# One set of scores per attention head, turned by TensorE after the exponential, instead of two sets of scores

### Which function is being tuned?

```python
# 4 heads of width 16 (the front)
def _L0_ffn_ref(x, ...):
    ...
    scores = jnp.einsum('bhtd,bhsd->bhts', q, k) / jnp.sqrt(jnp.float32(HD))
    scores = jnp.where(causal[None, None], scores, jnp.float32(-1e+30))
    att = jax.nn.softmax(scores, axis=-1)
    y = jnp.einsum('bhts,bhsd->bhtd', att, v)...
    ...
# 8 heads of width 64, keys and values fetched from a table (the back)
def _L1_ffn_ref(x, Wq_pk, pk_keys, Wq, keys_table, values_table, Wo):
    ...
    kv_scores, indices = _pk(x, Wq_pk, pk_keys)
    k = jnp.einsum('bnhk,bnhkd->bnhd', kv_scores, keys_table[ind])
    v = jnp.einsum('bnhk,bnhkd->bnhd', kv_scores, values_table[ind])
    sim = jnp.einsum('bihd,bjhd->bhij', q, k)
    sim = jnp.where(causal, sim, neg)
    attn = jax.nn.softmax(sim, axis=-1)
    out = jnp.einsum('bhij,bjhd->bhid', attn, v)
    ...
```

### What does the change do?

Scores are formed once, queries stationary, for one tile of 128 query rows at a time (the ninth tile is the one last token). VectorE adds the mask, writes the masked scores from PSUM to SBUF and takes the maximum of each row in one instruction; ScalarE takes the exponential in SBUF with the negated maximum as its bias; TensorE turns the exponentials in blocks of 128x128, up to four to a piece; ScalarE copies a piece back to SBUF; then the product with the values runs as before. The scale moves into the copy of the queries. The order on TensorE is: scores of the next tile, then the turns of this tile's pieces, each followed by the value product of the piece before. There is one bank for turned pieces. In the front scores use one bank, in the back two; the middle lane gives up one of its two banks. In the back the queries and keys are loaded twice, side by side, so that after the turn a copy stands on partitions 0 to 63 and one on 64 to 127, and successive chunks use the one and the other; the loads of the next head's queries and keys wait until this head's keys are turned, and the output buffer is no longer doubled. The weights of the merge are changed for both attentions.

```diff
+        TILES = [0, 1, 2, 3, 4, 5, 6, 8, 7]
+        COLS = [min((t + 1) * P, N_TOK) for t in TILES]
+        CHUNKS = [[(a, min(a + 512, w)) for a in range(0, w, 512)] for w in COLS]
+        GROUPED = [[range(j, min(j + 4, t + 1)) for j in range(0, t + 1, 4)] if t < NT - 1 else [range(NT)] for t in TILES]
...
+                self.probs = (arena.take("probs0", [P, 1024]), arena.take("probs1", [P, N_TOK]))
+                self.turned_probs = arena.take("turned_probs", [P, 3, 512])
...
+            R, hd, SB, halves = ln.base, hb.hd, hb.score_banks, hb.halves
+            TURN, OUT = R + SB * 512, R + (SB + 1) * 512
...
+                def score(p):
+                    t, rows = TILES[p], rows_in(p)
+                    for c, (a, b) in enumerate(CHUNKS[p]):
+                        n = first_chunk[p] + c
+                        if n >= SB:
+                            pe.wait_ge(*maxed(n - SB + 1))
+                        r, part = R + n % SB * 512, slice(n % halves * hd, (n % halves + 1) * hd)
+                        nc.tensor.matmul(psum[0:rows, r:r + b - a], qT[part, tile(t)], kT[part, a:b],
+                                         start=True, stop=True).then_inc(*scored.up())
+                def turn(i):
+                    p, js = pieces[i]
+                    pe.wait_ge(*exped(p + 1))
+                    if i >= 1:
+                        pe.wait_ge(*probs_out(i))
+                    probs, rows = hb.probs[p % 2], rows_in(p)
+                    for j in js:
+                        width = min(P, N_TOK - j * P)
+                        o = TURN + j % 4 * P if rows > 1 else TURN + j
+                        last = nc.tensor.transpose(psum[0:width, o:o + rows], probs[0:rows, tile(j)], ident[0:rows, 0:rows])
+                    last.then_inc(*probs_turned.up())
+                def weigh(i):
+                    p, js = pieces[i]
+                    t, rows = TILES[p], rows_in(p)
+                    pe.wait_ge(*probs_out(i + 1))
+                    if p == 4 and js[0] == 0:
+                        pe.wait_ge(*normed(1))
+                    turned_probs = hb.turned_probs[:, i % 3]
+                    c = OUT + (t % 4 if rows > 1 else 4) * (hd + 1)
+                    for j in js:
+                        if rows > 1:
+                            last = nc.tensor.matmul(psum[:, c:c + hd + 1], turned_probs[:, j % 4 * P:(j % 4 + 1) * P], v_of(j),
+                                                    start=(j == 0 and p in (0, 4)), stop=(j == t and p in (3, 8)))
+                        else:
+                            k = min(P, N_TOK - j * P)
+                            last = nc.tensor.matmul(psum[0:1, c:c + hd + 1], turned_probs[0:k, j:j + 1], v_of(j)[0:k],
+                                                    start=False, stop=False)
+                    last.then_inc(*weighed.up())
...
+                score(0)
...
+                for p in range(NT):
+                    if p + 1 < NT:
+                        score(p + 1)
+                    for i in range(first_group[p], first_group[p + 1]):
+                        turn(i)
+                        if i >= 1:
+                            weigh(i - 1)
+                    yield cost(p)
...
+                def exponential(p):
+                    act.wait_ge(*neg_ready(p + 1))
+                    rows, probs = rows_in(p), hb.probs[p % 2]
+                    nc.scalar.activation(probs[0:rows, 0:COLS[p]], probs[0:rows, 0:COLS[p]], ACT.Exp,
+                                         bias=hb.neg_max[0:rows, p:p + 1]).then_inc(*exped.up())
+                def fetch(i):
+                    p, js = pieces[i]
+                    act.wait_ge(*probs_turned(i + 1))
                     if i >= 3:
                         act.wait_ge(*weighed(i - 2))
...
+                    if rows_in(p) > 1:
+                        w = len(js) * P
+                        ins = nc.scalar.copy(hb.turned_probs[:, i % 3, 0:w], psum[:, TURN:TURN + w])
+                    else:
+                        nc.scalar.copy(hb.turned_probs[:, i % 3, 0:NT - 1], psum[:, TURN:TURN + NT - 1])
+                        ins = nc.scalar.copy(hb.turned_probs[0:1, i % 3, NT - 1:NT], psum[0:1, TURN + NT - 1:TURN + NT])
+                    ins.then_inc(*probs_out.up())
+                exponential(0)
...
+                for p in range(NT):
+                    for i in range(first_group[p], first_group[p + 1]):
+                        fetch(i)
+                        if i == first_group[p] and p + 1 < NT:
+                            exponential(p + 1)
...
+                def maxima(p):
+                    rows, t = rows_in(p), TILES[p]
+                    if p >= 2:
+                        dve.wait_ge(*probs_turned(first_group[p - 1]))
+                    for c, (a, b) in enumerate(CHUNKS[p]):
+                        n = first_chunk[p] + c
+                        dve.wait_ge(*scored(n + 1))
+                        r = R + n % SB * 512
+                        if rows > 1 and b == COLS[p]:
+                            mask = strip[:, 512 - (b - a):512]
+                        else:
+                            mask = strip[0:rows, 0:1].broadcast_to([rows, b - a])
+                        nc.vector.tensor_tensor_reduce(
+                            hb.probs[p % 2][0:rows, a:b], psum[0:rows, r:r + b - a], mask, 1.0, LOWEST, ALU.add, ALU.max,
+                            accum_out=hb.part_max[0:rows, p, c:c + 1]).then_inc(*maxed.up())
+                    dve.wait_ge(*maxed(first_chunk[p + 1]))
+                    nc.vector.tensor_reduce(hb.neg_max[0:rows, p:p + 1], hb.part_max[0:rows, p, 0:len(CHUNKS[p])], AX.X,
+                                            ALU.max, negate=True).then_inc(*neg_ready.up())
+                maxima(0)
...
-            hb = HeadBuffers(arena, C, C)
+            hb = HeadBuffers(arena, C, 2, 2)
...
+            def load_keys(sp, h):
+                for r in range(2):
+                    load(sp, h, q_h[:, :, r], dram_q[bass.ds(b, 1), :, h * C:(h + 1) * C].rearrange("a n c -> (a n) c"))
+                    load(sp, h, k_h[:, :, r], dram_kv[bass.ds(b, 1), :, h, 0:C].rearrange("a n d -> (a n) d"))
...
-            hb = HeadBuffers(arena, 16, 32)
+            hb = HeadBuffers(arena, 16, 1, 1)
...
-            yield from paced(4.9, rotary_heads(q_all, k_all, v_all, hb))
+            yield from paced(2.0, rotary_heads(q_all, k_all, v_all, hb))
...
-            yield from paced(4.1, heads(b))
+            yield from paced(1.6, heads(b))
```

More of the change, by code:

```diff
@@ L61, in constants @@
         "c_after": np.where(k > q, NEG, 0.0),
-        "c_afterT": np.where(q > k, NEG, 0.0),
         "c_upto": np.where(q <= k, 1.0, 0.0),
@@ L355, in build @@
         eps = sb("eps", [P, 3])
-        ident_h, after_h, afterT_h = [sb(n, [P, P], BF16)[:] for n in ("ident_h", "after_h", "afterT_h")]
+        strip = sb("strip", [P, 512])
+        loads.append((strip[:, 512 - P:512], io["c_after"]))
         s_rtemp = sb("s_rtemp", [P, 8])
@@ L471, in _ @@
                     nc.vector.reciprocal(s_rtemp[:], s_temp)
-                    for dst, src in ((ident_h, ident), (after_h, after), (afterT_h, afterT)):
-                        nc.vector.tensor_copy(dst, src)
+                    nc.vector.memset(strip[:, 0:512 - P], 0.0)
                     nc.vector.tensor_tensor(r_bias[:], r_b[:, 0:1], r_b[:, 1:2], ALU.add)
@@ L481, in build @@
         back = Lane(nc, "back", 3 * 512, Arena(nc, low + FRONT_BYTES, nc.sbuf_usable_end))
-        mid = Lane(nc, "mid", 6 * 512, None)
-        SIMS, KV = 6 * 512, 7 * 512
+        mid = Lane(nc, "mid", 7 * 512, None)
+        SIMS = 7 * 512
         def turn_tiles(base, src, rows):
@@ L670, in build, with __init__ @@
+        GROUPED = [[range(j, min(j + 4, t + 1)) for j in range(0, t + 1, 4)] if t < NT - 1 else [range(NT)] for t in TILES]
         class HeadBuffers:
-            def __init__(self, arena, hd, k_row):
-                self.hd, self.k_row = hd, k_row
+            def __init__(self, arena, hd, score_banks, halves):
+                self.hd, self.score_banks, self.halves = hd, score_banks, halves
                 self.qT, self.kT = arena.take("qT", [P, NP]), arena.take("kT", [P, NP])
[L676 to L679, removed]
+                self.probs = (arena.take("probs0", [P, 1024]), arena.take("probs1", [P, N_TOK]))
+                self.turned_probs = arena.take("turned_probs", [P, 3, 512])
+                self.part_max, self.neg_max = arena.take("part_max", [P, NT, 3]), arena.take("neg_max", [P, NT])
@@ L690, in attention, with rows_in, cost @@
[L690 to L699, removed]
-            def tile(t):
-                return slice(t * P, (t + 1) * P)
+        def attention(ln, hb, scale, q_of, k_of, v_of, out_of, out_last, new_keys=True, ready=None, out_free=None, sync=None):
+            (q_turned, k_turned, qT_out, kT_out, scored, maxed, neg_ready, exped, probs_turned, probs_out, weighed,
+             summed, normed) = ln.signals(
```

(147 more changed lines are left out.)

60 lines of the change are left out of this document (2 added, 58 removed).

### What did one profiled run look like?

The page is one execution under the profiler, slowest core; times in us unless marked ns, Lnnn a source line. Parts: engine busy times, 40 slices in busy tenths (PEclk is TensorE's granted clock), DMA queues, the critical chain, the costliest instruction groups (busy, mean ns, idle before and its releaser), DMA issues. The chain is left out here.

```text
span 15524.2 us, 132309 instructions
## 1 busy us (share of the span) xinstructions
PE 11671.6 (75%) x38112; PEld 7396.4 (48%) x38112; DVE 9186.3 (59%) x32346; ACT 2351.7 (15%) x3515; POOL 8124.7 (52%) x8204
## 2 busy tenths in 40 slices
PE   6864566988679876899669886798768986665596
PEld 3433333555346543555445553565435654443364
DVE  2156675656765575755856566655756558666413
ACT  0110011111211121111211121111111112100111
POOL 0017774665456553665546554665546655577500
PEclk6565565555755566555765557555665557555555
DMA  0011212211212112221122112111122111222100
GB/s 16 3 31 55 59 54 61 56 54 49 57 48 56 55 40 53 59 56 49 39 60 58 51 50 53 54 53 55 40 56 57 53 50 38 67 69 63 45 14 9
DMA packets 706310, 754.57 MB, mean 49 GB/s; under 512 B 493858, under 2 KB 538883, under 8 KB 705492
## 3 DMA queue, kind: packets, MB, share of 16 engines
q0 software_dynamic: 262400, 537.92, 12.1%
q1 hardware_dynamic: 443126, 207.67, 5.4%
HBM read 654.53 MB, written 90.49 MB: 48 GB/s over the span
## 5 line engine op out<-in xcount | busy, mean ns | idle before, releaser
L1660 POOL DMA_INDIRECT rows<-in_k_table,gidx x8192 | 8115.9, 991 | 6476.6 <-issue 2297.0
L1784 DVE SCALAR_TENSOR_TENSOR acc<-rows,wnow,acc 128x128 f32<-128x128 f32 x7168 | 2060.3, 346 | 665.4 <-DMA rows<-in_k_table,gidx 348.8
L727 PE MATMUL psum<-kT,qT 64*128 64x512 f32 (+7 forms) x1920 | 1380.4, 841 | 155.6 <-DVE part_max L838 155.6
L772 PE MATMUL psum<-qT,kT 65*128 65x512 f32 (+7 forms) x1920 | 1423.9, 844 | 0.6
L838 DVE TENSOR_REDUCE part_max<-psum 128x1 f32<-128x512 f32 (+3 forms) x1152 | 612.6, 553 | 1236.8 <-PE psum L732 728.7
L790 PEld LDWEIGHTS psum<-v_h,probs 128*128 128x128 f32 x4608 | 1086.9, 322 | 403.0 <-issue 326.4
L414 PE MATMUL psum<-front_xT,w 64*85 64x512 f32 (+1 forms) x1536 | 1044.9, 848 | 310.9 <-DVE hid L1297 111.7
L829 ACT ACTIVATE probs<-psum 128x512 f32<-128x512 f32 (+3 forms) x1152 | 563.7, 491 | 3565.3 <-PE psum L772 3283.3
L790 PE MATMUL psum<-v_h,probs 128*128 128x65 f32 x4608 | 1058.6, 397 | 58.2 <-ACT probs L829 35.3
L861 DVE RECIPROCAL r_sum<-psum 128x4 f32<-128x4 f32 x192 | 34.8, 181 | 1418.7 <-PE psum L790 1418.7
L414 PEld LDWEIGHTS psum<-front_xT,w 64*85 64x85 f32 x1536 | 355.7, 251 | 1022.7 <-issue 717.1
(11 more groups left out here) (470 smaller groups left out, 17263.9 us busy)
## 6 DMA issues: line engine op xcount, KB each, us to landing
rows<-in_k_table,gidx POOLq DMA_INDIRECT x8192, 2.5
dram_kv<-kv_tile SPq DMA_DIRECT2D x64, 512.0 KB
dram_qpk<-qpkT SPq DMA_DIRECT2D x32, 576.0 KB
qt<-dram_qpk SPq DMA_DIRECT2D x72, 256.0 KB, 3.9
dram_y<-y_h SPq DMA_DIRECT2D x64, 288.0 KB
y_all<-dram_y SPq DMA_DIRECT2D x8, 2304.0 KB, 10.7
series<-in_x SPq DMA_DIRECT2D x16, 1024.0 KB, 9.2
dram_q<-q_all SPq DMA_DIRECT2D x8, 2048.0 KB
```

The lines of the kernel that those rows point to most:

```text
L727: last = nc.tensor.matmul(psum[:, r:r + min(b, own) - a], qT[0:hd, tile(t)], kT[0:hd, a:min(b, own)], start=True, stop=True)
L772: last = nc.tensor.matmul(psum[:, r + lo - first:r + 512], kT[0:K, tile(j)], qT[0:K, lo:first + 512], start=True, stop=True)
L1660: nc.gpsimd.indirect_dma_start(out=row(n, k), out_offset=None, in_=io["k_table"], in_offset=bass.IndirectOffsetOnAxis(ap=gidx[:, t % 2, h, ...
L1784: ins = nc.vector.scalar_tensor_tensor(acc[:, k % 2], row(n, k), w, acc[:, k % 2], ALU.mult, ALU.add)
```

### How long did it take before?

| what | value |
|---|---|
| profiled execution, its own time / its span | 15525.97 us / 15524.2 us |
| TensorE (PE) busy | 11671.6 us, 75% |
| weight loads of TensorE (PEld), overlap with PE | 7396.4 us, 48% |
| VectorE (DVE) busy | 9186.3 us, 59% |
| ScalarE (ACT) busy | 2351.7 us, 15% |
| GpSimd (POOL) busy | 8124.7 us, 52% |
| granted TensorE clock, mean | 0.571 of full speed |
| mask matmuls, lines 732 and 769 | 218.1 and 231.1 us of PE |
| maximum of a chunk, line 838 (1152 of them) | 612.6 us of DVE, 553 ns each |
| exponential of a block, line 829 (1152 of them) | 563.7 us of ACT, 491 ns each |

### What happened to the run time?

New time over old: 0.9629, so faster.

The changed kernel takes 14906.08 us, the median of 2 runs (14898.38 to 14913.78), against 15480.56 us: a ratio of 0.9629, with a 95% interval of 0.9534 to 0.9724. That is 574 us, where 1370 us were forecast. The profiled execution spans 14912.0 us at a mean granted clock of 0.583, against 15524.2 us at 0.571 before. The kernel before, timed again beside the experiments, took 15489.17 and 15477.35 us, so times of different occasions can be compared.

The account below looks back on a forecast made before the run. TensorE was taken to set the pace; 1020 us from six full passes, about 170 from the first and last, perhaps 80 from two gather passes and 100 from the halves made 1370 us, hence 14100 us, range 13500 to 14800.

Parts of the forecast that it names:

- some 1930 us less: TensorE, whole kernel: 2943 us of work removed, some 1010 us of turns added, a net loss of about 1930 us.
- The removed groups: TensorE: second set of scores 1423.9 + 559.1 + 330.8 us, turned maxima 179.6, mask matmuls 449.2; together 2943 us.
- The price of the turns: TensorE, 96 heads: 36 full turns at 0.24 us and 9 single-row ones at 0.22 each, 822 + 186, some 1010 us.
- the 100 us given to them: Alternating halves: a weight load and part of a matmul run beside the neighbour's matmul, put at 100 us.
- 70% of the relief: Full passes: of 240 us freed on TensorE, 70% reaches the span, 170 us times six, 1020 us; the rest becomes waits.
- TensorE's share of busy time was read as the pace of a full pass: Stretch of the full passes: TensorE sets the pace, busy 1310.70 of 1600 us against 981.57 for VectorE.
- The first and the last pass: End passes with 4 and 8 heads: forecast to save about 170 us together.
- the 20 us of relief: TensorE, each head: the net loss of about 1930 us of work comes to 20 us a head.
- The two passes with gathers beside one lane: Passes in which the gathers run beside one lane only: forecast to save perhaps 80 us.
- VectorE was called free to take more: VectorE writes what it only reduced before; it was said to have room, busy 981.57 of 1600 us.
- the way to no gain at all: 864 tile chains losing 2.2 us each, 1900 us, would keep time near 15500 us; within 2% was given 0.07.

### Why was the prediction right in direction and wrong in size?

**The main cause of the gain** is that TensorE does less: 11671.6 us of busy time became 9637.9, since the second set of scores, its masks and the turned maxima are gone, and only turns of the exponentials came in. The forecast was some 1930 us less and a bit for the halves; 2034 us were measured. That the total came close is luck: its two parts were both mis-sized, and the errors made up for each other.

**Turning busy time of groups into a net relief missed.** With every chunk on one half of the partitions TensorE is busy 10122.0 us, so removing the second set, net of the turns, gives 1550 us and not 1930. The removed groups were added as if they followed one another; the busy time of a group includes the time in which it overlaps the next group, and a sum of groups counts that twice. The removed groups add up to 2943 us, but by the starts and ends of the records in the trace of the kernel before, no other matmul ran for only 2295 us of that. The price of the turns was about right, 1010 us forecast and 1069 measured.

**The halves were worth more than the 100 us given to them.** Successive chunks of scores use the lower and the upper half of the partitions in turn. Two chunks of 512 keys took 3.78 us on one half and 2.08 us on alternating halves; the forecast let only a weight load and a part of a matmul overlap. TensorE loses 484 us by it, and with one half the kernel took 15125.39 us instead of 14906.08, so the halves carry 219 of the 574 us. The Trainium skill, "TensorE: Matmul & The Clock Gate", Part 3, "The mechanism", says that small matmuls placed on different row groups of the array overlap. The trace agrees, with 2.08 us for a pair whose operands lie on different halves of the partitions.

**That 70% of the relief reaches the time in a full pass is the step that failed.** A full pass, with front, middle and back lane, fell from 1802 us to 1736, by 66 us, where TensorE's busy time in it fell by (8691.6 - 7176.0) / 6 = 253 us: 26%. Most of the loss is not in the attention itself. With the choice of rows and the gathers left out of both kernels, a full pass falls by 199 us (1598 to 1399) where TensorE's busy time falls by (8387.8 - 6840.3) / 6 = 258 us, 77%, and the whole falls by 1668 us (13302.85 to 11634.91). **The main cause of the shortfall is the middle lane, the choice of rows and the gathers: it takes 1668 - 574 = 1094 us of the gain back.** TensorE's share of busy time was read as the pace of a full pass, but GpSimd's gathers run to within 13 us of its end in both kernels. In a full pass GpSimd is gathering, or between two gathers without a wait that the profile shows, for (6092.7 + 1686.1) / 6 = 1296 us before and (6133.7 + 1715.5) / 6 = 1308 us after. That did not shrink; its waits for VectorE's accumulations did, from 371 to 293 us. The granted clock is no part of the loss, at 0.571 before and 0.583 after. Nor does the PSUM bank that the middle lane gave up show as one: its matmuls that write the bank left over stood idle 226.7 us, against 223.2 before.

The parts that the runs separate:

- The merge lets the gathers run over. The attentions were given smaller weights and the middle lane kept its own, so it is planned to outlast the front by 146 units of planned cost instead of 52, and in the last 100 us of a full pass TensorE is busy 5.36 us; its wait for the last gathered row grew from 142.6 to 826.4 us. With the gathers paced to end together with the front that wait fell to 154.2 us, but the time only to 14723.18 us, by 183 us, as other waits took its place, the scores' wait for VectorE above all (606.2 to 902.2 us).
- VectorE's accumulations of gathered rows, for which GpSimd waits before it can gather into the same buffers again, stand in the same queue as the row maxima that the scores now wait for. With them cut from 128 columns to 16, on top of that pacing, VectorE lost 889 us and the time 353 us more (14369.72 us).
- What is left, a full pass of 1647 us with the accumulations cut against 1399 us without the middle lane, was not taken apart further: the gathers' own pace, the landing of their rows, the order of the queues and the transfers all remain in it.

**The passes at both ends.** The first and the last pass were forecast to save about 170 us together and saved 59 + 179 = 238: with no gathers beside it the change pays 179 / 8 = 22 us a head in the back, as much as the 20 us of relief that were forecast. The two passes with gathers beside one lane were forecast to save 80 us and lost 24. They take 1424 and 1416 us with the gathers, 868 and 716 us without. In the first of them GpSimd is gathering for 1024.2 us, between gathers without a wait for 303.7 us, and waiting for accumulations for 7.6 us. The gathers set the length of these passes, and no relief of TensorE reaches it.

**VectorE was called free to take more, and that was too simple.** It was busy 59% of the span, and its added work was small (9186.3 to 9267.7 us). But each tile of scores is now a chain over three engines, and TensorE's waits inside the attentions grew from 640 to 992 us in the six full passes: by 165 us for ScalarE, by 103 for SyncE, which issues the loads and stores of a head, and by 82 for VectorE. With the middle lane left out of both kernels they grew as much, from 381 to 733 us, so this much is the price of the new attention itself. It is the chain that was named as the way to no gain at all; it is real, at 352 us, and far from the 1900 us of that case. TensorE's idle time in these passes grew by 1117 us in all: beside the chain, 499 us (49.5 to 548.5) are the wait for the last gathered row, and the rest is spread over other lines.

### What carries over to other kernels?

Relief of the busiest engine is worth what the next bound leaves of it: before multiplying a saving by a share, look for a stretch in which another lane sets the length (here the second pass, 1421 us with the gathers and the front alone) and do not expect a fuller stretch to fall below it. In a program that is merged by planned costs, a change to one part's length shifts every other part; look at the end of a stage for an engine that goes idle while another still runs. Do not add busy times of overlapping groups without a look at how much of each ran alone.

### What did the runs show of the hardware that was not expected?

Two float32 matmuls with 64 rows each, on the lower and the upper half of the partitions, took 2.08 us together, for two chunks of 512 columns in four records, against 3.78 us on one half, at a granted clock of 0.50 in both: the second chunk adds little to the 1.89 us of one. A VectorE accumulation shrinks far less than its columns: from 128 to 16 columns its busy time went from 2062.6 / 7168 = 0.29 us to 1233.7 / 7168 = 0.17 us. For VectorE, adding the mask, writing 512 masked scores from PSUM to SBUF and taking their maximum in one instruction took 688 ns, where the maximum alone had taken 687; only a read of the accumulator, 82 ns, came on top. And an indirect gather of 128 rows kept GpSimd busy for 8161.6 / 8192 = 1.0 us, with 0.30 us to the next one even where nothing held it:

```profile
1506.62 0.95 POOL L1646 DMA_INDIRECT rows<-in_k_table,gidx  x1 [0.30 <-issue]
1507.87 0.95 POOL L1646 DMA_INDIRECT rows<-in_k_table,gidx  x1 [0.30 <-issue]
```
